# Two graph layers over 64 items: V's bias added to the rows of x_mid by GpSimd, and a new order of every engine's list

## The chip, the cores and the metric

One core of a Trainium2 chip. The metric is the device time of one execution in microseconds, the median of the runs shown.

## The reference

There are 64 items of 128 rows and 384 columns (x), each with a 128 x 128 adjacency matrix. The computation has two residual blocks:

```python
h = jnp.maximum(_layernorm(x, axis=-1), 0.0)
x = x + _L0_gnn_ref(h, adj, ...)      # two layers, below
h = jnp.maximum(_layernorm(x, axis=-1), 0.0)
x = x + _L1_gnn_ref(h, adj, Wq, bq, Wk, bk, Wv, bv, beta)
```

Each of the two layers of the first block computes `u = h h^T / sqrt(384)`, a softmax over it, multiplies it by the adjacency, divides by the row sum, and takes `ctx = upper(attn) @ (h Wl + bl) + diag(attn) * (h Ws + bs) + lower(attn) @ (h Wr + br)`; then a normalisation with gain and shift, and a relu. The second block is attention with 12 heads of 32 columns: q, k, v with biases, scores plus beta times the adjacency, masked where that is zero, a softmax, and `probs @ v`. The rows of the probabilities sum to one, so v's bias comes out of the attention as bv itself.

## The kernel before

An item fills the 128 partitions. Matmul operands are split into two fp16 halves (high and low), and a product is three matmuls: high by high, high by low, low by high. A projection (`project_rows`, line 288) is thus nine matmuls of 384 columns into one PSUM bank; `project_columns` (line 305) makes q and k transposed in 27 matmuls of 128 columns each; `similarity` (line 314) is nine matmuls of 128 columns; `context` (lines 320 and 321) is two fp32 matmuls; `scores_of` (line 328) and `apply_probs` (line 337) use the array in groups of 32 rows or columns. `project_values` puts one more matmul ahead of V's nine (line 294): a matrix of 1/64 by a matrix that holds the high half of the bias in 64 partitions and the low half in the others, which starts the sum in V's bank with the bias.

The work is a software pipeline. Every engine has a function `step(t, on)`, called for t = 0 to 75, and `if on[k]` means: do this entry for item t - k. One call with all entries on is a round here. Inside a step each engine has its own list of entries, written out by hand, and runs it in order; engines meet only at semaphores (`wait_ge`). A wait written under `if not all(on)` is done only in the first and last steps, and is implied by others in the middle. The k of an entry is counted per engine, so only differences on one engine compare. Most tiles have two buffers, x_mid four. Eight PSUM banks are shared by all steps, and many of TensorE's waits are for a bank to be read out.

The names, by engine. Numbers 0 and 1 are the two layers.

- TensorE: similarity 0 and 1, LEFT, RIGHT and SELF projections of both layers, the transposes of delta (lines 408 and 380), context 0 and 1, Q and K, scores, V, apply_probs.
- VectorE: u_max (reduce), mask_delta (line 620), proj (adding the bias to a projection: L730, L768 and others), ctx (combining context and self part: L695, L782), scaled and o_rows or y_rows (normalisation: L762, L816, L804, L654), x_mid (first block's sum, L675), low halves (L617), low halves of k and q (L630), scores pieces (L636, three for each of four groups of heads, with the running maximum), low halves of the probabilities (L663, L719, L746, L789), v's low half (L823), out's low half (L750), and the final three passes on y_out (L799, L643, L658: add the halves, multiply by 1/sum, add x_mid).
- ScalarE: high halves (relu), the exponentials (L459), Square sums for the variances (sq_junk), row sum of x (sum_junk, L586), the negative maxima (u_nbias, s_nbias), copies out of PSUM.
- GpSimd: variances and the power -1/2 (var_eps, rstd), h_rows (L887, L910), masks of the transposed delta (L836, L838), its diagonal (L842), denominators, adj_cut (L919).
- SyncE: all loads and stores, and the DMA transposes of fp16 halves: hT for three places, probsT for four groups of heads, and out. Its queue too is one list in order.

In TensorE's list the round goes: similarity 1, RIGHT1, context 0, K, Q, LEFT1, LEFT0, transpose 1, apply_probs, SELF1, RIGHT0, scores, transpose 0, context 1, V, similarity 0, SELF0.

Of the kernel before, what the change touches and what calls it, by code (L numbers as in the profile page):

```python
# [31 lines left out]
def graph_block_program(nc: bass.Bass, x, adj, wl, bl, ws, bs, wr, br, ln_w, ln_b,  # L32
# [45 lines left out]
    x_mid = [sb(f"x_mid_{s}", [128, D]) for s in range(3)]  # L78
# [13 lines left out]

    bv_part, bv_ones = sb("bv_part", [128, D], F16), sb("bv_ones", [128, 128], F16)
# [20 lines left out]
    x_mid.append(late[6])  # L114
# [5 lines left out]

# [10 lines left out]
    h_made, o_made, y_made, x_mid_made = sem("h_made", 2), sem("o_made"), sem("y_made"), sem("x_mid_made")  # L131
# [30 lines left out]
    def slots(t):  # L162
        return [(t - k) % 2 for k in range(13)]
# [19 lines left out]
    def _(sp):  # L183
# [29 lines left out]
        def step(t, on):  # L213
            n, p = counts(t, (2, 3, 4, 5, 6, 8, 10, 11, 12)), slots(t)
# [5 lines left out]
            if on[11]:  # L220
                sp.wait_ge(p_lo_made[3], n[11])
                transpose_probs(probsT[p[11]], prob_halves[p[11]], 3, pT_landed[3][p[11]])
            if on[3]:
                if not all(on):
                    sp.wait_ge(low_made[0], n[3])
                sp.wait_ge(proj_done[0][SELF], n[5])
                transpose_halves(hT[0][p[3]], halves[0][p[3]], hT_landed[0][p[3]])
            if is_step(t, 3):
                load_biases(0)
                load_norm_constants(0)  # L230
            if is_step(t, 4):
# [5 lines left out]
            if is_step(t, 5):  # L237
# [3 lines left out]
            if on[2] and t >= 4:  # L241
                sp.wait_ge(delta_made[0], n[4])
                sp.dma_start(adj_in[0][p[2]][:, :], rows_of(adj, t - 2)).then_inc(adj_loaded[0][p[2]], 16)
            if on[12]:
                if not all(on):
                    sp.wait_ge(y_out_made, n[12])
                sp.dma_start(rows_of(out, t - 12), y_out[p[12]][:, :]).then_inc(out_stored[p[12]], 16)
            if on[10]:
                if not all(on):
                    sp.wait_ge(p_lo_made[1], n[10])  # L250
                transpose_probs(probsT[p[10]], prob_halves[p[10]], 1, pT_landed[1][p[10]])
            if on[6]:
                sp.wait_ge(low_made[1], n[6])
                transpose_halves(hT[1][p[6]], halves[1][p[6]], hT_landed[1][p[6]])
            if on[6] and t >= 8:
                sp.wait_ge(adj_bias_made, n[8])
                sp.dma_start(adj_in[2][p[6]][:, :], rows_of(adj, t - 6)).then_inc(adj_loaded[2][p[6]], 16)
            if on[0] and t >= 2:
                if not all(on):
                    sp.wait_ge(h_made[0], n[2])  # L260
                sp.dma_start(x_in[0][p[0]][:, :], rows_of(x, t)).then_inc(x_loaded[0][p[0]], 16)
            if on[10]:
                sp.wait_ge(p_lo_made[2], n[10])
                transpose_probs(probsT[p[10]], prob_halves[p[10]], 2, pT_landed[2][p[10]])
# [3 lines left out]
            if on[8]:  # L268
                sp.wait_ge(low_made[2], n[8])
                transpose_halves(hT[2][p[8]], halves[2][p[8]], hT_landed[2][p[8]])  # L270
            if on[6]:
                sp.dma_start(adj_in[1][p[6]][:, :], rows_of(adj, t - 6)).then_inc(adj_loaded[1][p[6]], 16)
                sp.dma_start(x_in[1][p[6]][:, :], rows_of(x, t - 6)).then_inc(x_loaded[1][p[6]], 16)
            if on[10]:
                transpose_probs(probsT[p[10]], prob_halves[p[10]], 0, pT_landed[0][p[10]])
# [8 lines left out]
    def _(pe):  # L284
        def project_rows(dst, h, n, done):
            for k in range(KT):
                for a, b in ((HI, HI), (HI, LO), (LO, HI)):
                    last = nc.tensor.matmul(dst[:, 0:D], h[:, a, k, :], w_part[b][:, n, k, :],  # L288
                                            start=(k == 0 and (a, b) == (HI, HI)),
                                            stop=(k == KT - 1 and (a, b) == (LO, HI)))  # L290
            last.then_inc(done, 1)

        def project_values(dst, h, done):
            nc.tensor.matmul(dst[:, 0:D], bv_ones[:, :], bv_part[:, :], start=True, stop=False)  # L294
            for k in range(KT):
                for a, b in ((HI, HI), (HI, LO), (LO, HI)):
                    last = nc.tensor.matmul(dst[:, 0:D], h[:, a, k, :], w_part[b][:, VW, k, :], start=False,  # L297
# [44 lines left out]
        def step(t, on):  # L342
            n, loads, p = counts(t, (2, 3, 5, 6, 7, 8, 9)), dma_counts(t, (1, 5, 7, 9)), slots(t)
            if on[5]:
                if not all(on):
                    pe.wait_ge(s_made[0], n[8])
                pe.wait_ge(hT_landed[1][p[5]], loads[5])
                similarity(bank[2], hT[1][p[5]], u_done[1])
                if is_step(t, 5):
                    pe.wait_ge(w_lo_made, SPLIT_ORDER.index(3 + RIGHT) + 1)  # L350
                pe.wait_ge(s_made[2], n[8])
                project_rows(bank[7], hT[1][p[5]], 3 + RIGHT, proj_done[1][RIGHT])
            if on[3]:
                if not all(on):
                    pe.wait_ge(proj_biased[0][RIGHT], n[3])
                pe.wait_ge(dT_made[0], n[3])
                context(bank[6], deltaT[0][p[3]], proj[0][p[3]], ctx_done[0])
            if on[7]:
                if is_step(t, 7):
                    pe.wait_ge(w_lo_made, SPLIT_ORDER.index(KW) + 1)  # L360
                pe.wait_ge(hT_landed[2][p[7]], loads[7])
                pe.wait_ge(proj_biased[0][SELF], n[3])
                project_columns(bank[5], hT[2][p[7]], KW, k_done)
                if is_step(t, 7):
                    pe.wait_ge(w_lo_made, SPLIT_ORDER.index(QW) + 1)
                pe.wait_ge(e_made[0], n[2])
                project_columns(bank[3], hT[2][p[7]], QW, q_done)
            if on[5]:
                if is_step(t, 5):
                    pe.wait_ge(w_lo_made, SPLIT_ORDER.index(3 + LEFT) + 1)  # L370
                if not all(on):
                    pe.wait_ge(ctx_made[1], n[6])
                project_rows(bank[0], hT[1][p[5]], 3 + LEFT, proj_done[1][LEFT])
            if on[2]:
                if is_step(t, 2):
                    pe.wait_ge(w_lo_made, SPLIT_ORDER.index(LEFT) + 1)
                project_rows(bank[1], hT[0][p[2]], LEFT, proj_done[0][LEFT])
            if on[5]:
                pe.wait_ge(delta_made[1], n[5])
                nc.tensor.transpose(bank[4][:, 0:S], delta[1][p[5]][:, :], ident[:, :]).then_inc(dT_done[1], 1)  # L380
            if on[9]:
                pe.wait_ge(pT_landed[1][p[9]], loads[9])
                pe.wait_ge(pT_landed[2][p[9]], loads[9])
                pe.wait_ge(pT_landed[3][p[9]], loads[9])
                pe.wait_ge(pT_landed[0][p[9]], loads[9])
                pe.wait_ge(ctx_made[0], n[3])
                apply_probs(bank[6], p[9], pv_done)
            if on[5]:
                if is_step(t, 5):
                    pe.wait_ge(w_lo_made, SPLIT_ORDER.index(3 + SELF) + 1)  # L390
                pe.wait_ge(k_made, n[7])
                project_rows(bank[5], hT[1][p[5]], 3 + SELF, proj_done[1][SELF])
            if on[2]:
                if is_step(t, 2):
                    pe.wait_ge(w_lo_made, SPLIT_ORDER.index(RIGHT) + 1)
                pe.wait_ge(dT_copied[1], n[5])
                project_rows(bank[4], hT[0][p[2]], RIGHT, proj_done[0][RIGHT])
            if on[7]:
                pe.wait_ge(q_made, n[7])
                scores_of([bank[2], bank[3], bank[7], bank[1]], qT[p[7]], kT[p[7]], s_done)  # L400
            if on[2]:
                if is_step(t, 2):
                    pe.wait_ge(fills_made, 1)
                if not all(on):
                    pe.wait_ge(delta_made[0], n[2])
                    pe.wait_ge(ctx_made[0], n[3])
                pe.wait_ge(oT_lo_made, n[9])
                nc.tensor.transpose(bank[6][:, 0:S], delta[0][p[2]][:, :], ident[:, :]).then_inc(dT_done[0], 1)  # L408
            if on[5]:
                if not all(on):  # L410
                    pe.wait_ge(proj_biased[1][LEFT], n[5])
                pe.wait_ge(dT_made[1], n[5])
                context(bank[0], deltaT[1][p[5]], proj[1][p[5]], ctx_done[1])
            if on[7]:
                if is_step(t, 7):
                    pe.wait_ge(w_lo_made, SPLIT_ORDER.index(VW) + 1)
                    pe.wait_ge(w_lo_made, 9 + 1)
# [540 lines left out]
```

## Time and profile before

| | us |
|---|---|
| median of 3 runs | 1262.38 (1261.5 to 1262.44) |
| profiled execution, its own time | 1262.06 |
| its span, first to last instruction | 1260.3 |
| TensorE busy | 1210.5 |
| VectorE busy | 1144.0 |
| ScalarE busy | 1020.2 |
| GpSimd busy | 610.9 |

The span is what the trace covers; the profiled execution's own time is 1.8 us longer. PE is TensorE, PEld its weight loads, DVE VectorE, ACT ScalarE, POOL GpSimd, SPq SyncE's queue. Busy time counts every instruction's length once. L288 is line 288 of the kernel. Starts of successive instructions can lie closer than their lengths, because they are pipelined.

### The profile page before, as it was taken

The numbers are of one execution on the slowest core, as the hardware profiler recorded it, in microseconds if no ns is written. First come the engines' busy times: TensorE is split into PE (matmuls) and PEld (weight loads), VectorE is DVE, ScalarE is ACT, GpSimd is POOL, SyncE is SP. The second block draws the span as 40 slices with busy tenths as digits, with TensorE's granted clock in tenths as the row PEclk, the third lists the DMA queues.
The fourth block names the chain that finished last, engine by engine and source line by source line (L and its number), as shares of the span: only waits on it lengthen the run. The fifth ranks groups of instructions, "written<-read, shape, count | busy, mean of one in ns | idle before, by whom it ended". The sixth has DMA issues, their size and how long they took to land.

```text
span 1260.3 us, 39655 instructions
## 1 busy us (share of the span) xinstructions
PE 1210.5 (96%) x13952; PEld 829.3 (66%) x13952; DVE 1144.0 (91%) x4234; ACT 1020.2 (81%) x4366; POOL 610.9 (48%) x1353
## 2 busy tenths in 40 slices
PE   5899999999999999999999999999999999999973
PEld 3566676666666676676666667666667667667652
DVE  3878999999999999999999999999999999999995
ACT  5668888888888888888888888888888888877884
POOL 2465545545445455455455554554544545543420
PEclk8899999999999999999999999999999999999996
DMA  9445666676766766675676566566676676666565
GB/s 269 106 78 105 137 128 124 133 130 124 129 131 122 127 130 131 121 144 117 125 134 127 123 136 129 121 135 127 127 129 132 121 129 129 131 110 122 120 116 105
DMA packets 471224, 161.09 MB, mean 128 GB/s; under 512 B 417009, under 2 KB 471025, under 8 KB 471025
## 3 DMA queue, kind: packets, MB, share of 16 engines
q1 hardware_dynamic: 469824, 156.79, 63.2%
q8 instruction: 110, 1.80, 0.6%
q10 hardware_dynamic: 1200, 1.77, 0.4%
q14 instruction: 90, 0.73, 0.2%
HBM read 45.22 MB, written 12.58 MB: 46 GB/s over the span
## 4 chain that ended last, share of the span: by engine, by line
PE 92%; DVE 3%; DMA 2%; SPq 1%; ACT 1%; issue 0%; DVEq 0%
PE bank L288 44%; PE bank L305 15%; PE bank L297 7%; PE bank L320 7%; PE bank L321 6%; PE bank L314 5%; PE bank L337 3%; PE bank L328 3%; PE bank L408 1%; DMA x_in<-in_x 1%; PE bank L294 1%; DVE scores L636 1%; DMA hT<-halves 1%; PE bank L380 1%; DMA probsT<-prob_halves 0%; DVE w_lo L613 0%
## 5 line engine op out<-in xcount | busy, mean ns | idle before, releaser
L288 PE MATMUL bank<-w_hi,hT 128*128 128x384 f16 x2304 | 608.0, 328 | 0.6 <-DVE s_max L636 0.5
L288 PE MATMUL bank<-w_lo,hT 128*128 128x384 f16 x1152 | 377.6, 328 | 0.0
L288 PEld LDWEIGHTS bank<-w_hi,hT 128*128 128x128 f16 x2304 | 226.4, 98 | 142.3 <-issue 3.7
L459 ACT ACTIVATE probs<-scores,s_nbias 128x128 f32<-128x128 f32 x768 | 297.0, 390 | 0.0
L305 PE MATMUL bank<-hT,w_hi 128*128 128x128 f16 x2304 | 203.1, 221 | 7.1 <-DMA hT<-halves 7.1
L305 PEld LDWEIGHTS bank<-hT,w_hi 128*128 128x128 f16 x2304 | 181.6, 99 | 29.7 <-issue 13.5
L305 PE MATMUL bank<-hT,w_lo 128*128 128x128 f16 x1152 | 199.3, 221 | 0.0
L636 DVE CUSTOM_DVE_ANT_0 scores<-bank,adj_bias 128x128 f32<-128x128 f32 x768 | 171.9, 285 | 4.1
L288 PEld LDWEIGHTS bank<-w_lo,hT 128*128 128x128 f16 x1152 | 113.3, 98 | 59.8 <-issue 2.5
L459 ACT ACTIVATION_READ_ACCUMULATOR probs<-scores,s_nbias 128x1 f32 x768 | 146.7, 191 | 0.0
L842 POOL TENSOR_SCALAR_AFFINE_SELECT diag_only<-delta 128x128 f32<-128x128 f32 x128 | 40.7, 318 | 157.2 <-DVE delta_sum L620 157.0
L305 PEld LDWEIGHTS bank<-hT,w_lo 128*128 128x128 f16 x1152 | 113.7, 99 | 0.0
L320 PE MATMUL bank<-proj,deltaT 128*128 128x384 f32 x256 | 105.2, 493 | 4.3 <-DVE proj L768 4.3
L321 PE MATMUL bank<-proj,deltaT 128*128 128x384 f32 x256 | 104.2, 489 | 0.0
L297 PE MATMUL bank<-w_hi,hT 128*128 128x384 f16 x384 | 104.1, 326 | 0.0
L836 POOL TENSOR_SCALAR_AFFINE_SELECT deltaT<-deltaT 128x128 f32<-128x128 f32 x128 | 37.6, 294 | 130.3 <-ACT deltaT L567 104.2
L314 PE MATMUL bank<-hT 128*128 128x128 f16 x1152 | 86.2, 220 | 10.8 <-DMA hT<-halves 10.8
L314 PEld LDWEIGHTS bank<-hT 128*128 128x128 f16 x1152 | 75.7, 99 | 27.3 <-DMA hT<-halves 10.8
L730 DVE TENSOR_TENSOR proj<-bank,bias 128x384 f32<-128x384 f32 x64 | 35.7, 558 | 59.6 <-PE bank L288 59.6
L558 ACT ACTIVATE s_nbias<-s_max 128x3 f32<-128x3 f32 x64 | 13.1, 204 | 89.5 <-DVE s_max L636 89.5
L857 POOL TENSOR_SCALAR var_eps<-sq_sum 128x1 f32<-128x1 f32 x64 | 35.9, 561 | 97.2 <-ACT sq_junk L516 97.1
L617 DVE SCALAR_TENSOR_TENSOR halves<-h_rows,halves 128x384 f16<-128x384 f32 x128 | 70.3, 549 | 9.9 <-ACT halves L495 9.9
(133 smaller groups left out, 3160.6 us busy)
## 6 DMA issues: line engine op xcount, KB each, us to landing
x_in<-in_x SPq DMA_DIRECT2D x128, 192.0 KB, 2.6
adj_in<-in_adj SPq DMA_DIRECT2D x192, 64.0 KB, 2.0
out<-w_room SPq DMA_DIRECT2D x64, 192.0 KB, 2.3
probsT<-prob_halves SPq DMA_TRANSPOSE x256, 3.1
hT<-halves SPq DMA_TRANSPOSE x192, 2.6
w_room<-w_room SPq DMA_TRANSPOSE x64, 2.7
w_room<-in_L_gnn_Wl ACTq DMA_DIRECT2D x1, 576.0 KB, 4.5
w_room<-in_L_gnn_Wr ACTq DMA_DIRECT2D x1, 576.0 KB, 6.2
```

The costliest lines, as they stand in the source:

```text
L288: last = nc.tensor.matmul(dst[:, 0:D], h[:, a, k, :], w_part[b][:, n, k, :], start=(k == 0 and (a, b) == (HI, HI)), stop=(k == KT - 1 and ...
L297: last = nc.tensor.matmul(dst[:, 0:D], h[:, a, k, :], w_part[b][:, VW, k, :], start=False, stop=(k == KT - 1 and (a, b) == (LO, HI)))
L305: last = nc.tensor.matmul(dst[:, m * S:(m + 1) * S], w_part[a][:, n, k, m * 128:(m + 1) * 128], h[:, b, k, :], start=(k == 0 and (a, b) == ...
L314: last = nc.tensor.matmul(dst[:, 0:S], h[:, a, k, :], h[:, b, k, :], start=(k == 0 and (a, b) == (HI, HI)), stop=(k == KT - 1 and (a, b) = ...
L320: nc.tensor.matmul(dst[:, 0:D], dT[:, 0, :], prj[:, LEFT, :], start=True, stop=False)
L321: nc.tensor.matmul(dst[:, 0:D], dT[:, 1, :], prj[:, RIGHT, :], start=False, stop=True).then_inc(done, 1)
L328: last = nc.tensor.matmul(dst[r][:, k * S:(k + 1) * S], q[a][quad, k, :], k_[b][quad, k, :], start=((a, b) == (HI, HI)), stop=((a, b) == ( ...
L337: last = nc.tensor.matmul(dst[r * HD:(r + 1) * HD, k * S:(k + 1) * S], v_half[s][a][:, h * HD:(h + 1) * HD], probsT[s][:, r, b, k, :], sta ...
L459: last = nc.scalar.activation(probs[s][:, r, k, :], scores[s][:, r, k, :], ACT.Exp, bias=s_nbias[s][:, r, k:k + 1], scale=A_SCALE, accum_o ...
L617: nc.vector.scalar_tensor_tensor(h[:, LO, :], src[:, :], 0.0, h[:, HI, :], ALU.max, ALU.subtract).then_inc(made, 1)
L636: last = nc.vector.tensor_tensor_reduce(out=scores[s][:, r, k, :], in0=b[:, k * S:(k + 1) * S], in1=adj_bias[s][:, :], scale=1.0, scalar=- ...
L842: nc.gpsimd.affine_select(out=dst[:, :], in_=d[:, :], compare_op=ALU.is_equal, fill=0.0, base=0, pattern=[[-1, 128]], channel_multiplier=1 ...
```

## The change

- The bias matmul goes, with its two constant tiles, their memset and the two one-time splits; V is a plain `project_rows`.
- GpSimd adds the loaded bias rows (bv_rows) to x_mid and writes x_bv, 128 x 384 fp32, once per item, right behind h_rows 1. VectorE's last pass on y_out adds x_bv in place of x_mid. x_mid now has two buffers, x_bv four (three of them in the room of the raw weights, which is why its first use waits for w_lo_made).
- Every engine's list is in a new order, with new banks and waits to match. Numbers of entries per round are otherwise the same.

TensorE's new round: similarity 0 (bank 5), transpose 1 (bank 0), SELF1 (7), SELF0 (6), Q (0), RIGHT0 (4), K (2), context 1 (5), context 0 (7), similarity 1 (1), RIGHT1 (0), scores (2, 5, 7, 4), LEFT1 (6), apply_probs (3), transpose 0 (0), V (1), LEFT0 (2).

VectorE's new round, from the entry that waits for the scores: scores pieces of group 0, mask_delta 1, pieces of group 2, group 1, y_rows, low half of probabilities 1, proj LEFT1, x_mid, probabilities 0, pieces of group 3, o_summed, proj LEFT0, u_max 0, probabilities 3, low half 0, scaled 0, out's low half, multiply y_out, v's low half, proj SELF0, proj SELF1, adj_bias, add x_bv, mask_delta 0, o_rows, reciprocal, q's low halves, proj RIGHT0, ctx 1, k's low halves, ctx 0, u_max 1, low half 2, probabilities 2, low half 1, proj RIGHT1, scaled 1.

ScalarE's new round: u_nbias 1, probabilities' high half 0, exponential of u 1, high half 1, exponentials 3, s_nbias 0, Square 0, high half 3, out's high half, copy of transposed delta 0, neg_mean 0, high half of h 0, s_nbias 2, sum_junk (x load), exponentials 0, copy of transposed delta 1, u_nbias 0, v's high half, Square 2, exponentials 2, exponential of u 0, Square 3, diagonal 0, q's high halves, s_nbias 1, neg_mean 2, diagonal 1, k's high halves, s_nbias 3, high half 2, high half of h 1, exponentials 1, neg_mean 1, high half of o, Square 1.

GpSimd's new round: h_rows 1, x_bv, var_eps 1, var_eps 3, diagonal 0, rstd 3, rstd 1, h_rows 0, var_eps 0, denominators 1 and 0, masks 1 and 0, adj_cut, var_eps 2, rstd 0, diagonal 1, rstd 2.

SyncE's new round: transpose of halves 2, adjacency loads 1 and 0, transpose of probabilities 2, x load 0, probabilities 1 and 0, halves 1, halves 0, probabilities 3, out's transpose, out's store, x load 1, adjacency load 2.

The diff, cut to the lines on the bias:

```diff
-    x_mid = [sb(f"x_mid_{s}", [128, D]) for s in range(3)]
+    x_mid = two("x_mid", [128, D])
+
+    x_bv = [sb("x_bv_0", [128, D])]
...
-    bv_part, bv_ones = sb("bv_part", [128, D], F16), sb("bv_ones", [128, 128], F16)
...
-    x_mid.append(late[6])
+    x_bv += late[6:9]
...
-        def project_values(dst, h, done):
-            nc.tensor.matmul(dst[:, 0:D], bv_ones[:, :], bv_part[:, :], start=True, stop=False)
...
-                project_values(bank[4], hT[2][p[7]], v_done)
+                pe.wait_ge(e_made[1], n[7])
+                project_rows(bank[1], hT[2][p[10]], VW, v_done)
...
-        def split_bv():
-            nc.scalar.activation(bv_part[:, :], bv_rows[:, :], ACT.Copy, scale=W_SCALE).then_inc(w_hi_made, 1)
...
-                nc.vector.tensor_tensor(y_out[p[10]], y_out[p[10]], x_mid[(t - 10) % 4][:, :], ALU.add).then_inc(y_out_made, 1)
+                dve.wait_ge(att_made, n[11])
+                nc.vector.tensor_tensor(y_out[p[11]], y_out[p[11]], x_bv[(t - 11) % 4][:, :], ALU.add).then_inc(y_out_made, 1)
...
+            if on[11]:
+                pool.wait_ge(neg_mean_made[2], n[11])
+                pool.wait_ge(rstd_made[2], n[11])
+                nc.gpsimd.tensor_scalar(h_rows[1][p[11]][:, :], x_mid[p[11]][:, :], neg_mean[2][p[11]][:, :], rstd[2][p[11]][:, :],
+                                        ALU.add, ALU.mult).then_inc(h_made[1], 1)
+            if on[12]:
+                if is_step(t, 12):
+                    pool.wait_ge(att_consts_loaded, 16 * N_ATT_CONSTS)
+                    pool.wait_ge(w_lo_made, 9)
+                pool.wait_ge(y_out_made, n[16])
+                nc.gpsimd.tensor_tensor(x_bv[(t - 12) % 4][:, :], x_mid[p[12]][:, :], bv_rows[:, :], ALU.add).then_inc(x_bv_made, 1)
+            if on[10]:
+                pool.wait_ge(sq_sum_made[1], n[10])
...
-        nc.gpsimd.memset(bv_ones[:, :], 1.0 / 64).then_inc(memsets_made, 1)
```

## Rows read from the trace of the kernel before

**Rows 1.** The page, busy time: engine, us, share of the span, instructions.
```profile
PE 1210.5 (96%) x13952; PEld 829.3 (66%) x13952; DVE 1144.0 (91%) x4234; ACT 1020.2 (81%) x4366; POOL 610.9 (48%) x1353
```

**Rows 2.** Busy time by stretch of the span, then granted clock, DMA share, GB/s.
```profile
600.00:800.00 200.00, 200.00 (x2333) 136.58 (x2332) 188.05 (x708) 166.65 (x724) 102.60 (x227) 1.00 0.65 128
...
1220.00:1240.00 20.00, 12.08 (x237) 9.51 (x234) 15.13 (x75) 16.04 (x68) 1.92 (x3) 0.91 0.60 102
```

**Rows 3.** The chain that ended last: steady passes of line 305, first, one, last.
```profile
129.28 3.02 PE bank L305 x54
...
596.94 3.02 PE bank L305 x54
...
1139.43 3.01 PE bank L305 x54
```

**Rows 4.** TensorE in one steady round: start us, length, line, tiles.
```profile
606.31 0.33 PE L288 MATMUL bank<-w_hi,hT 128*128 128x384 f16 x1
606.57 0.23 PE L328 MATMUL bank<-kT_hi,qT_hi 32*128 32x128 f16 x4
...
607.35 0.81 PE L320 MATMUL bank<-proj,deltaT 128*128 128x384 f32 x2
...
608.64 0.33 PE L294 MATMUL bank<-bv_part,bv_ones 128*128 128x384 f16 x1
608.80 0.33 PE L297 MATMUL bank<-w_hi,hT 128*128 128x384 f16 x1
```

**Rows 5.** VectorE in the same round; in brackets, idle time before and its releaser.
```profile
599.68 0.86 DVE L630 SCALAR_TENSOR_TENSOR kT_lo<-bank,bqk,kT_hi 128x128 f16<-128x128 f32 x3
600.46 0.55 DVE L617 SCALAR_TENSOR_TENSOR halves<-h_rows,halves 128x384 f16<-128x384 f32 x1
...
602.92 0.56 DVE L730 TENSOR_TENSOR proj<-bank,bias 128x384 f32<-128x384 f32 x1 [0.98 <-PE bank L288]
...
607.30 0.29 DVE L636 CUSTOM_DVE_ANT_0 scores<-bank,adj_bias 128x128 f32<-128x128 f32 x1
...
607.52 0.29 DVE L636 CUSTOM_DVE_ANT_0 scores<-bank,adj_bias 128x128 f32<-128x128 f32 x1
...
611.99 0.61 DVE L804 SCALAR_TENSOR_TENSOR ctx<-ctx,rstd,shift 128x384 f32<-128x384 f32 x1
612.52 0.55 DVE L810 TENSOR_TENSOR proj<-bank,bias 128x384 f32<-128x384 f32 x1
612.98 0.61 DVE L816 SCALAR_TENSOR_TENSOR ctx<-ctx,neg_mean,gain 128x384 f32<-128x384 f32 x1
```

**Rows 6.** GpSimd in the same round.
```profile
612.48 0.66 POOL L910 TENSOR_SCALAR h_rows<-x_in,neg_mean,rstd 128x384 f32<-128x384 f32 x1
...
614.17 1.05 POOL L919 TENSOR_SCALAR adj_bias<-adj_in 128x128 f32<-128x128 f32 x1
```

**Rows 7.** Waits from 200 to 1150 us: total us, times, longest us.
```profile
POOL var_eps L901 <- ACT sq_junk L578: 82.2, 51, 1.9
```

**Rows 8.** The x load of line 261, 200 to 1150 us.
```profile
DMA to landing us min/median/max: 2.5/2.6/4.4
```

**Rows 9.** The chain near the start: start us, us, what.
```profile
21.25 6.97 DMA x_in<-in_x
...
31.30 3.87 DVE w_lo L613 x3
...
56.80 0.50 PE bank L314 x9
```

**Rows 10.** The chain from 1165 us to the end.
```profile
1184.87 0.20 DVE scores L636
...
1212.58 0.48 DVE halves L617
...
1225.23 0.48 DVE halves L617
...
1237.12 0.20 DVE scores L636
```

More of the change, by code:

```diff
@@ L240, in step @@
                 load_attention_constants()
[L241 to L247, printed above, removed]
             if on[10]:
                 if not all(on):
[L250 to L264, printed above, removed]
+                    sp.wait_ge(p_lo_made[3], n[10])
+                transpose_probs(probsT[p[10]], prob_halves[p[10]], 3, pT_landed[3][p[10]])
             if on[11]:
@@ L342, in step @@
         def step(t, on):
[L343 removed]
+            n, loads, p = counts(t, (4, 5, 7, 8, 10, 11, 13)), dma_counts(t, (4, 7, 10, 12)), slots(t)
+            if on[4]:
+                pe.wait_ge(hT_landed[0][p[4]], loads[4])
+                pe.wait_ge(s_made[1], n[11])
+                similarity(bank[5], hT[0][p[4]], u_done[0])
+            if on[8]:
+                if not all(on):
+                    pe.wait_ge(delta_made[1], n[8])
+                pe.wait_ge(dT_copied[0], n[5])
+                nc.tensor.transpose(bank[0][:, 0:S], delta[1][p[8]][:, :], ident[:, :]).then_inc(dT_done[1], 1)
+                if is_step(t, 8):
+                    pe.wait_ge(w_lo_made, SPLIT_ORDER.index(3 + SELF) + 1)
+                if not all(on):
+                    pe.wait_ge(s_made[2], n[11])
+                project_rows(bank[7], hT[1][p[8]], 3 + SELF, proj_done[1][SELF])
@@ L344, in step @@
+            if on[8]:
+                if not all(on):
+                    pe.wait_ge(proj_biased[1][LEFT], n[8])
+                pe.wait_ge(dT_made[1], n[8])
+                pe.wait_ge(e_made[0], n[4])
+                context(bank[5], deltaT[1][p[8]], proj[1][p[8]], ctx_done[1])
             if on[5]:
                 if not all(on):
-                    pe.wait_ge(s_made[0], n[8])
-                pe.wait_ge(hT_landed[1][p[5]], loads[5])
-                similarity(bank[2], hT[1][p[5]], u_done[1])
@@ L349, in step @@
-                if is_step(t, 5):
+                    pe.wait_ge(proj_biased[0][LEFT], n[5])
+                pe.wait_ge(dT_made[0], n[5])
+                pe.wait_ge(proj_biased[1][SELF], n[8])
+                context(bank[7], deltaT[0][p[5]], proj[0][p[5]], ctx_done[0])
+            if on[7]:
+                if not all(on):
+                    pe.wait_ge(v_made, n[11])
+                pe.wait_ge(hT_landed[1][p[7]], loads[7])
+                similarity(bank[1], hT[1][p[7]], u_done[1])
+                if is_step(t, 7):
@@ L378, in step @@
[L378 to L387, printed above, removed]
@@ L403, in step @@
+            if on[4]:
+                if is_step(t, 4):
                     pe.wait_ge(fills_made, 1)
                 if not all(on):
[L405 to L413, printed above, removed]
@@ new lines, in step @@
+            if on[9]:
+                if is_step(t, 9):
+                    act.wait_ge(w_lo_made, 9)
+                act.wait_ge(s_nbias_made[2], n[9])
+                exp_scores(2, p[9], p_made[2])
+            if on[2]:
+                act.wait_ge(u_nbias_made[0], n[2])
+                nc.scalar.activation(e_rows[0][p[2]][:, :], bank[5][:, 0:S], ACT.Exp, bias=u_nbias[0][p[2]][:, :],
+                                     scale=U_SCALE, accum_out=e_sum[0][p[2]][:, :]).then_inc(e_made[0], 1)
@@ new lines, in step @@
+            if on[3]:
+                dve.wait_ge(high_made[1], n[3])
+                low_half(o_rows[p[3]], halves[1][p[3]], low_made[1])
+            if on[4]:
+                if is_step(t, 4):
+                    dve.wait_ge(biases_scaled, 2)
+                dve.wait_ge(proj_done[1][RIGHT], n[4])
+                nc.vector.tensor_tensor(proj[1][p[4]][:, RIGHT, :], bank[0][:, 0:D], bias3[:, 1, RIGHT, :],
+                                        ALU.add).then_inc(proj_biased[1][RIGHT], 1)
```

768 lines of the change are left out of this document (378 added, 390 removed).

## The prediction

> **What bounds the kernel now.** I read the page's busy times first [rows 1], then the busy time by stretch [rows 2], the chain that ended last in order of time [rows 3, 9, 10], and one steady round of each engine [rows 4 to 6]. TensorE is busy 96% of the span, and in the middle 200.00 of 200 us, while VectorE has 188.05 and ScalarE 166.65. No wait of TensorE shows there: it paces the kernel. Line 305 comes again every (1139.43 - 129.28)/54 = 18.706 us [rows 3]; that is the round, in which each engine does one item's worth of every step. VectorE idles 6% of it, and its one large wait is 0.98 us, for TensorE [rows 5]. TensorE is not full at the ends: the chain then waits for loads and for the weights' low halves [rows 9], and in the last 60 us it is VectorE's and latency's (TensorE 12.08 of 20 us) [rows 2, 10]. The trace to judge is thus: 64 items of TensorE work, a fill and a drain.
>
> **The bias matmul goes.** It starts at 608.64 and the next matmul at 608.80, 0.1625 us per 384-column matmul [rows 4] (nine steps of it give 1.46 for a projection). One per item, in the open on the engine that paces: 64 x 0.1625 = -10.4 us. The round becomes 18.54 us. Its one-time helpers (two splits of the bias, one memset), each one 384-column pass or less, stand in the fill beside other work: 0, at best -1.
>
> **TensorE's new order.** The groups are the same, so the round's length changes only through what stands next to what. A full-array group followed by the 32-row scores costs 606.57 - 606.31 - 0.16 = 0.10 us [rows 4], and I take the way back for the same. Before and after there are four such switches per round (into and out of scores and apply_probs), so 0; one switch more or dearer would be 64 x 0.10 = +6, one cheaper -6.
>
> **VectorE in the new order.** Removed: nothing per round; its 188.05/200 x 18.71 = 17.6 us stay, leaving 0.9 of 18.54; by start-to-start times (0.46 for a 384-column pass, 0.53 for one with two SBUF inputs and a column scalar, 0.21 for one of twelve scores pieces, 0.78 for three low halves of k [rows 5]) it is 17.4 and 1.1. I laid TensorE's groups end to end (0.5 for a similarity [rows 9], 1.3 for a context [rows 4], 1.5 for a projection, K or Q, 0.6 for scores) from similarity 0 at 0: SELF1 0.7, SELF0 2.2, Q 3.6, RIGHT0 5.1, K 6.6, context 1 8.1, context 0 9.4, similarity 1 10.7, RIGHT1 11.2, scores 12.7, LEFT1 13.3, apply_probs 14.8, transpose 0 15.4, V 15.6, LEFT0 17.1. VectorE's scores piece 0 can start at 13.5 (now 0.73 behind the scores' start [rows 4, 5]); the 26 entries from there to proj RIGHT0 need 13.0 us, so it stands at the combining of context 1 at 26.5 to 27.0, while context 1 is done at 18.54 + 9.4 = 27.9 and seen 0.2 later. All of its slack, 1.1 us, becomes this one wait. Ten entries later (4.4 us) it is back at the scores, at 14.0. Checking TensorE against that: k's low half is ready 1.8 us before the scores want it, context 0's bank 1.3 us before, scores piece 0 out of its bank 2.4 us before LEFT0, context 1 combined long before similarity 0. TensorE meets no wait: 0.
>
> **ScalarE, SyncE.** ScalarE's work is 166.65/200 of 18.71 = 15.6; it has 2.9 us of slack. Walked through in the same way, its waits fall at dT_copied[1], u_nbias[0] (0.8 each) and k_hi (1.6). One new tight place: the x load of the next item is issued behind two transposes at about 15.7, and its reader sum_junk would run at 17.0. With a landing of 2.6 us [rows 8] it waits some 1.3 us each round, taken out of the two 0.8 us waits behind it: 0 for the span. At 4.4, the longest, q_hi comes 0.5 late and VectorE's wait absorbs it. SyncE keeps its 14 issues per round, which leave it waiting in both orders. The probability transposes, moved ahead of the out transpose, land 6 us or more before apply_probs: 0.
>
> **GpSimd's new add.** 128 x 384 with two SBUF inputs is not in the trace. Below: the same tile with one input, 0.66; above: the dearest rate, 1.05 for 128 columns, times three, 3.2 [rows 6]. I take 1.0, nearest to the same shape. It stands behind h_rows 1, which is done at about 25.6, and in front of var_eps 1, whose squares come at 31.0; GpSimd waited 82.2/51 = 1.6 us for them before too [rows 7]. Even 3.2 fits the 5.4 us gap: 0. Its wait for y_out_made falls just before (24.9), with the same cover. VectorE's final add is unchanged, reading x_bv. GpSimd's rstd 1, behind five small instructions, is ready some 1 us before VectorE's y_rows; that is its tightest.
>
> A rule speaks against this. The rows: h_rows ran 612.48 to 613.14 on GpSimd; VectorE's line 816, two SBUF inputs, started at 612.98 inside it and took its usual 0.61 [rows 5, 6], so no hold shows. The Trainium skill, SBUF — State Buffer, Who interferes with whom, says that a VectorE instruction with two SBUF inputs and a GpSimd instruction that reads SBUF exclude each other for a whole instruction. By that rule, this trace not agreeing, the new add could hold one VectorE instruction per round; that result is the rival below. In my layout the add lies beside q's low half and proj RIGHT0, which read PSUM.
>
> **Fill and drain.** The new order lets TensorE run further ahead before the first scores: one item more of RIGHT0, SELF0, RIGHT1, both similarities, both contexts, one transpose: 3 x 1.46 + 2 x 0.5 + 2 x 1.3 + 0.1 = 8.1 us later scores of item 0. The same work is then missing in the drain. That now takes 1237.12 - 1184.87 = 52.3 us for four items [rows 10], bound by VectorE, then by the loop low half, transpose, K and Q, low halves, scores, next low half, 12.65 us [rows 10]. In the new order that low half stands ahead of the scores in VectorE's list, so the loop is about 2.1 us shorter, 10.5, for the last two items, and the two before take VectorE 13.1 and 12.2: 46.3, 6.0 less. The two items before these take 1184.87 - (1139.43 + 607.30 - 596.94) = 35.1 us now [rows 3, 5, 10]; in the new order VectorE has 16.3 and 14.6 of work left: 4.2 less. After the last scores nothing I find differs. In the fill, x loads sit one item later behind the weights (6.97 us for one to land, 3.87 for the low halves [rows 9]), but TensorE has ctx 0 and RIGHT0 of item 1 to do meanwhile; I count 0, bounds -3 and +4. Together 8.1 - 10.2 + 1 (rounded up for latencies not walked) = -1, bounds -5 and +5.
>
> **Sum.** 1260.3 - 10.4 - 1 = 1248.9 span. The profiled execution took 1262.06, 1.8 around its span, and the median is 0.3 more: 1251.0 us.
>
> **Rivals.** (1) Switches on TensorE dearer by one per round, +6 to +10: 1257 to 1261. For: neighbours are new, and a transpose next to apply_probs has an fp32 weight load. Against: counts are equal. (2) The shared port: VectorE held once a round for the add, 0.66 to 1.3 us, against 1.1 of slack. At 1.3, 0.2 too much in 57 rounds: +11, 1262, no change. Against: [rows 5, 6]. (3) The other side, slower: the x load. It decides from a landing of about 5.8 us, where ScalarE's v_hi, behind sum_junk and exp 0, holds VectorE longer than 1.1 us; each further 0.1 costs 57 x 0.1 = 5.7. At 6.5: 57 x 0.7 = +40, 1291. For: the issue is now right behind two transposes, and one load took 6.97 beside the weights [rows 9]. Against: 4.4 is the longest of 48 in steady state [rows 8]. (4) The drain gives its part and the fill costs nothing: 1244.
>
> **Chances.** Forecast 0.72, own range 1246.5 to 1256.5; (1) 0.09, (2) 0.06, (3) 0.08, (4) 0.05. 0.2% is 2.5 us, about what a measurement can tell. Slower: (3), 0.08. Within: (2) and the upper third of (1), 0.09. Faster: 0.83. The range of 8 in 10 leaves out (3), (2) and half of (4): 1246 to 1259.
>
> **What would show it.** Line 305's distance 18.54 (+-0.03); TensorE fully busy in 200 to 1150; no VectorE wait over 0.3 per round but for TensorE's context 1, near 1.1; ScalarE waiting about 1.3 at sum_junk for the x load; the add near 1.0 us with GpSimd idle behind it; first scores some 8 us later than now, the last four items' scores within 47 us. I am wrong if TensorE shows waits in the middle, or if fill and drain move the end by over 5 us.

## The result and the profile after

The changed kernel takes 1257.84 us (median of 7 runs, 1256.08 to 1258.83) beside 1262.21 for the kernel before on the same chip (7 runs, 1260.99 to 1262.44): a ratio of 0.9966, with a 95% interval of 0.9957 to 0.9976. It is faster, by 4.4 us where 11.3 was forecast. The time lies in the range, but most of the gain is missing.

The page's busy times after, in the form of [rows 1]:

```profile
PE 1203.5 (96%) x13888; PEld 823.3 (66%) x13888; DVE 1143.6 (91%) x4233; ACT 1010.6 (80%) x4365; POOL 766.8 (61%) x1416
```

TensorE has the 64 bias matmuls less, VectorE is unchanged. GpSimd grew by 155.9 us, of which the 64 adds are only 64.

Busy time by stretch (us, then PE, PEld, DVE, ACT and POOL, granted clock, DMA share, GB/s), to be read against [rows 2]:

```profile
600.00:800.00 200.00, 199.72 (x2348) 137.09 (x2350) 188.50 (x704) 167.86 (x739) 129.46 (x237) 1.00 0.66 128
1220.00:1240.00 20.00, 11.90 (x236) 8.80 (x240) 17.05 (x78) 17.76 (x79) 1.02 (x1) 0.76 0.66 133
```

TensorE still paces, but 0.28 us are missing in the first stretch, where before there was not one gap. In the second the granted clock is 0.76, where it was 0.91: near both ends of the span TensorE is part of the time at 1.2 GHz in place of 2.4, in every kernel here, and not for equally long. From 46 us on, to about 1200, it is at 2.4 throughout.

To see where the time went I cut each span at three events that both kernels have: the first matmul of the scores of item 0, of item 57 and of item 63. TensorE's timeline (start, length, line), the kernel before:

```profile
83.51 0.23 PE L328 MATMUL bank<-kT_hi,qT_hi 32*128 32x128 f16 x4
...
1149.06 0.23 PE L328 MATMUL bank<-kT_hi,qT_hi 32*128 32x128 f16 x4
...
1236.24 0.23 PE L328 MATMUL bank<-kT_hi,qT_hi 32*128 32x128 f16 x4 [1.26 <-DVE qT_lo L630]
```

And after:

```profile
91.39 0.23 PE L318 MATMUL bank<-kT_hi,qT_hi 32*128 32x128 f16 x4
...
1151.49 0.23 PE L318 MATMUL bank<-kT_hi,qT_hi 32*128 32x128 f16 x4
...
1230.60 0.23 PE L318 MATMUL bank<-kT_hi,qT_hi 32*128 32x128 f16 x4 [1.88 <-DVE kT_lo L626]
```

With the ends of the spans (1260.3 and 1256.3) this gives the first two lines of the table below. The fill takes 7.9 us more, the 57 rounds in the middle 5.5 less, the drain (from item 57's scores to item 63's) 8.1 less, and the tail behind the last scores 1.6 more. The sum is -4.0, the difference of the spans.

The middle is all at full clock. Fill and drain are not, and this has to be kept apart from what an edit does. The mark of it is Q and K of one item, 54 matmuls, 3.02 us long in the chain [rows 3]. In the kernel before the chain has them at the last two items so:

```profile
1216.39 4.83 PE bank L305 x54
...
1229.55 4.83 PE bank L305 x54
```

That is 1.8 us more each time, for the same work.

| kernel | fill | middle | drain | tail | span |
|---|---|---|---|---|---|
| before | 83.5 | 1065.6 | 87.2 | 24.1 | 1260.3 |
| after | 91.4 | 1060.1 | 79.1 | 25.7 | 1256.3 |
| old_order_no_bias | 82.3 | 1056.3 | 85.6 | 24.1 | 1248.2 |
| old_order_gpsimd_add | 82.3 | 1056.3 | 88.6 | 24.2 | 1251.4 |
| old_order_add_later | 82.2 | 1056.3 | 85.0 | 24.2 | 1247.8 |
| new_order_k_first | 92.0 | 1056.6 | 79.0 | 26.1 | 1253.6 |
| new_order_x_load_first | 89.3 | 1058.9 | 79.1 | 25.7 | 1252.9 |
| new_order_both | 89.8 | 1055.6 | 78.0 | 25.7 | 1249.1 |
| new_order_both_late_store | 90.4 | 1055.6 | 77.7 | 26.4 | 1250.1 |

In the middle a round was to become 18.54 us. It became 18.603, start of scores to start of scores, and three of the rounds were longer: 18.75, 19.04 and 19.26. Two views show why. First TensorE in a steady round, around the contexts:

```profile
606.15 0.22 PE L295 MATMUL bank<-hT,w_lo 128*128 128x128 f16 x1
606.20 0.86 PE L310 MATMUL bank<-proj,deltaT 128*128 128x384 f32 x2
606.90 0.81 PE L311 MATMUL bank<-proj,deltaT 128*128 128x384 f32 x2
607.55 0.81 PE L310 MATMUL bank<-proj,deltaT 128*128 128x384 f32 x2
608.20 0.81 PE L311 MATMUL bank<-proj,deltaT 128*128 128x384 f32 x2
```

Line 310 of context 1 stands right behind K's 128-column matmuls (line 295). It is 0.86 us long where the other three fp32 passes have 0.81, and the next one starts 0.70 us after it, where context 0's two start 0.65 apart. That is 0.05 of the 0.06 us per round.

Second, the waits from 200 to 1150 us (total, times, longest):

```profile
POOL var_eps L863 <- ACT sq_junk L602: 156.1, 51, 3.8
...
ACT sum_junk L522 <- DMA x_in<-in_x: 102.9, 49, 3.6
...
DVE ctx L773 <- PE bank L311: 41.3, 51, 1.5
...
DVE ctx L754 <- POOL rstd L914: 10.9, 26, 0.5
```

The forecast waits are there: VectorE stands 41.3/51 = 0.81 us a round at context 1 (near 1.1 was forecast), ScalarE 102.9/49 = 2.1 at sum_junk for the x load (1.3 was forecast). There is one more that the forecast did not have: GpSimd's rstd 0 (line 914) is late for VectorE's o_rows (line 754) in 26 rounds, by 0.5 us at most. The rstd 1 that I had called the tightest is not among the waits.

The x load (line 231) over the same stretch:

```profile
DMA to landing us min/median/max: 2.5/2.8/4.7
```

It lands hardly later than in [rows 8], but it is now issued behind two transposes, and when anything ahead of it or the load itself is slow, ScalarE stands 3.4 to 3.6 us. The copy of transposed delta (line 531) behind sum_junk then comes late for TensorE's Q (line 295), which is to overwrite that bank. SyncE's queue (start, length of the issue), ScalarE and TensorE in the longest round:

```profile
948.03 2.68 SPq L204 DMA_TRANSPOSE probsT<-prob_halves  x1
950.75 0.58 SPq L231 DMA_DIRECT2D x_in<-in_x  x1
```

```profile
954.21 0.52 ACT L522 ACTIVATE sum_junk<-x_in 128x384 bf16<-128x384 f32 x1 [3.61 <-DMA x_in<-in_x]
...
955.89 0.25 ACT L531 ACTIVATE deltaT<-bank 128x128 f32<-128x128 f32 x1
```

```profile
956.29 0.27 PE L295 MATMUL bank<-hT,w_hi 128*128 128x128 f16 x2 [0.50 <-ACT deltaT L531]
```

Here the load landed 3.46 us after its start, but the transpose ahead of it held the queue for 2.68 us, where it takes 1.21 in most rounds. In the round of 19.04 us it is the other way about: the transpose took 1.21 and the load, from 688.40, reached ScalarE at 693.11, 4.7 us later.

The new add is as estimated, and GpSimd is idle behind it:

```profile
606.38 0.67 POOL L853 TENSOR_SCALAR h_rows<-x_mid,neg_mean,rstd 128x384 f32<-128x384 f32 x1 [0.19 <-POOL rstd L920]
607.01 1.00 POOL L860 TENSOR_TENSOR x_bv<-x_mid,bv_rows 128x384 f32<-128x384 f32 x1
610.56 0.78 POOL L863 TENSOR_SCALAR var_eps<-sq_sum,den 128x1 f32<-128x1 f32 x1 [2.56 <-ACT sq_junk L602]
```

Beside it VectorE runs proj RIGHT0 and, from 607.75, context 1, each with one SBUF tile and one PSUM bank, at their usual lengths:

```profile
606.56 0.54 DVE L767 TENSOR_TENSOR proj<-bank,bias 128x384 f32<-128x384 f32 x1
607.75 0.61 DVE L773 SCALAR_TENSOR_TENSOR ctx<-proj,diag,bank 128x384 f32<-128x384 f32 x1 [0.65 <-PE bank L311]
```

### The profile page after: what moved, and what is told of

Same layout as the page of the kernel before. It is cut to its first block and busy times, and to the rows that moved or that the text cites. A ratio compares the mean times of both kernels' runs of the same rounds, so it can differ in the third digit from the quotient of the medians.

```text
span 1256.3 us, 39831 instructions
## 1 busy us (share of the span) xinstructions
PE 1203.5 (96%) x13888; PEld 823.3 (66%) x13888; DVE 1143.6 (91%) x4233; ACT 1010.6 (80%) x4365; POOL 766.8 (61%) x1416
## 5 line engine op out<-in xcount | busy, mean ns | idle before, releaser
L286 PE MATMUL bank<-w_lo,hT 128*128 128x384 f16 x1344 | 441.1, 328 | 0.0
L286 PEld LDWEIGHTS bank<-w_hi,hT 128*128 128x128 f16 x2688 | 267.9, 100 | 168.7 <-issue 4.8
L286 PEld LDWEIGHTS bank<-w_lo,hT 128*128 128x128 f16 x1344 | 132.2, 98 | 68.6 <-issue 1.5
L632 DVE CUSTOM_DVE_ANT_0 scores<-bank,adj_bias 128x128 f32<-128x128 f32 x768 | 175.9, 284 | 0.7 <-PE bank L318 0.7
L863 POOL TENSOR_SCALAR var_eps<-sq_sum,den 128x1 f32<-128x1 f32 x64 | 49.3, 770 | 190.2 <-ACT sq_junk L602 190.2
L834 POOL TENSOR_SCALAR_AFFINE_SELECT deltaT<-deltaT 128x128 f32<-128x128 f32 x128 | 64.5, 504 | 150.6 <-ACT deltaT L531 150.3
L522 ACT ACTIVATE sum_junk<-x_in 128x384 bf16<-128x384 f32 x64 | 33.4, 522 | 125.9 <-DMA x_in<-in_x 125.8
L830 POOL TENSOR_SCALAR den<-den 128x1 f32<-128x1 f32 x128 | 109.1, 853 | 13.3
L451 ACT ACTIVATE kT_hi<-bank,bqk 128x128 f16<-128x128 f32 x192 | 56.6, 365 | 54.6 <-PE bank L295 54.3
L773 DVE SCALAR_TENSOR_TENSOR ctx<-proj,diag,bank 128x384 f32<-128x384 f32 x64 | 39.2, 613 | 49.1 <-PE bank L311 49.1
```

Source lines behind the costliest of these rows:

```text
L451: last = nc.scalar.activation(dst[HI][:, m, :], b[:, m * S:(m + 1) * S], ACT.Identity, bias=bqk[:, j, m:m + 1])
L632: last = nc.vector.tensor_tensor_reduce(out=scores[s][:, r, k, :], in0=b[:, k * S:(k + 1) * S], in1=adj_bias[s][:, :], scale=1.0, scalar=- ...
L830: nc.gpsimd.tensor_scalar(d[:, 1:2], d[:, 0:1], d[:, 0:1], CTX_EPS * W_SCALE ** 2, ALU.mult, ALU.mult).then_inc(sq_made, 1)
L834: nc.gpsimd.affine_select(out=dT[:, 1, :], in_=dT[:, 0, :], compare_op=ALU.is_gt, fill=0.0, base=0, pattern=[[1, 128]], channel_multiplier=-1)
L863: nc.gpsimd.tensor_scalar(var_eps[1][p[10]][:, :], sq_sum[1][p[10]][:, :], 1.0 / D ** 3, den[1][p[10]][:, 1:2], ALU.mult, ALU.add).then_in ...
```

## The experiments

old_order_no_bias, old_order_gpsimd_add, new_order_k_first and new_order_x_load_first ran on one chip, where the kernel before took 1261.6 us (11 runs); old_order_add_later and the two called new_order_both on another, where it took 1262.35 (7 runs). The ratios are each to the kernel before on the same chip.

**old_order_no_bias.** The order of before; the bias matmul and its helpers are gone, and v's bias is left out of the computation. It prices the part that the forecast took as certain.

```diff
-            nc.tensor.matmul(dst[:, 0:D], bv_ones[:, :], bv_part[:, :], start=True, stop=False)
```

> The kernel before, its order untouched, with the bias matmul taken out and nothing in its place (v's bias is left out of the result). Theory (a matmul in the open on the engine that paces costs its spacing, 0.16 us, in every round): rounds of 18.544 us, 10.4 us less, about 1251.8 us. Rival (a round is set by something else, so the matmul was partly hidden): under 6 us less, over 1256 us. If the first holds, what the changed kernel lacks was lost by its new order or by GpSimd's add.

1250.33 us, ratio 0.9916 (0.9904 to 0.9928), span 1248.2. The round is 18.544, as forecast. The span is 12.1 us shorter, not 10.4: 9.2 in the middle, 1.3 in the fill and 1.6 in the drain. The matmul's are the 9.2, and 0.3 in the first two items of the drain. The fill holds none of the bias matmuls (the first starts at 85.58, behind the first scores). The matmuls of the two kernels start within 0.2 us of each other until 40.4 us, and by 42.7 the kernel before is 1.25 behind, for its clock. The stretch from 36 to 43 us, before and then without the matmul:

```profile
36.00:43.00 7.00, 6.24 (x17) 3.06 (x18) 6.14 (x13) 5.37 (x15) 3.64 (x10) 0.53 0.38 91
36.00:43.00 7.00, 6.11 (x27) 3.50 (x28) 6.14 (x13) 5.37 (x15) 3.66 (x10) 0.76 0.44 100
```

In the drain this kernel has one long pass of Q and K in its chain, where the kernel before had two:

```profile
1217.43 4.83 PE bank L303 x54
```

One pass at 1.8 us less covers the rest of the 1.6.

**old_order_gpsimd_add.** As before it, and GpSimd adds the bias rows to x_mid in place, right behind h_rows 1. This is the whole change of algorithm without the new order.

```diff
             if on[8]:
...
+                nc.gpsimd.tensor_tensor(x_mid[(t - 8) % 4][:, :], x_mid[(t - 8) % 4][:, :], bv_rows[:, :], ALU.add).then_inc(x_bv_made, 1)
```

> The kernel before in its own order, without the bias matmul, and with GpSimd adding the bias rows to x_mid in place, right behind h_rows 1. Theory (the add is covered, the new order costs the missing 6 us): as old_order_no_bias within 1 us, near 1252, and so faster than the changed kernel by some 6 us. Rival (the add takes its price from VectorE through the shared port, 0.1 us or more per round): 4 us or more above old_order_no_bias.

1253.19 us, ratio 0.9927 (0.9915 to 0.9938). That is 2.9 us above old_order_no_bias, between what the theory (1) and the rival (4) asked for. The rounds stay at 18.544; in the profiled execution the drain is 3.0 us longer than without the add. VectorE and GpSimd in one round:

```profile
600.21 1.31 DVE L751 SCALAR_TENSOR_TENSOR ctx<-ctx,neg_mean,gain 128x384 f32<-128x384 f32 x1
```

```profile
600.11 1.00 POOL L880 TENSOR_TENSOR x_mid<-x_mid,bv_rows 128x384 f32<-128x384 f32 x1
```

Here the add does meet a VectorE instruction with two SBUF inputs, and that one takes 1.31 us in place of 0.61. It does so in every round. The group of this line over 200 to 1130 us (count, busy us, mean ns, idle before) and, below it, the same line in the next kernel:

```profile
L751 DVE SCALAR_TENSOR_TENSOR ctx<-ctx,neg_mean,gain 128x384 f32<-128x384 f32 x50 | 65.6, 1311 | 0.0
```

**old_order_add_later.** The same, with the add moved behind the masks of layer 0, where VectorE runs scores pieces, which read PSUM.

```diff
                 mask_deltaT(deltaT[0][p[4]], dT_made[0])
+            if on[8]:
...
+                nc.gpsimd.tensor_tensor(x_mid[(t - 8) % 4][:, :], x_mid[(t - 8) % 4][:, :], bv_rows[:, :], ALU.add).then_inc(x_bv_made, 1)
```

> old_order_gpsimd_add with GpSimd's add moved from behind h_rows 1 to behind the masks of layer 0, where VectorE runs the scores pieces, which read PSUM and one SBUF tile. Theory (behind h_rows 1 the add holds VectorE's scaled 0, which has two SBUF inputs: 1311 ns in place of 608; the steady rounds have slack for that, the drain has not): scaled 0 back at about 608 ns, VectorE busy 1143 us in place of 1176, steady rounds 18.54 as before, the drain 3 us shorter: 1250.3 us, as old_order_no_bias. Rival (the 3 us are the add's own chain, x_mid to the final sum): 1253 us again, wherever it stands.

```profile
L751 DVE SCALAR_TENSOR_TENSOR ctx<-ctx,neg_mean,gain 128x384 f32<-128x384 f32 x50 | 30.5, 609 | 0.0
```

```profile
603.83 1.00 POOL L890 TENSOR_TENSOR x_mid<-x_mid,bv_rows 128x384 f32<-128x384 f32 x1
```

1249.82 us, ratio 0.9903 (0.9889 to 0.9918), span 1247.8. The hold is gone, 609 ns again: VectorE was held by the add, and it costs nothing in the middle, where VectorE has slack.

What the hold costs in the drain is less than the 3.6 us by which the drain is now shorter. From the scores of item 59 to those of item 61, all at full clock, it is 28.6 us with the add behind h_rows 1, and 27.4 with the add moved: 1.3 us. The last two items take 26.3 and 24.0, and there the clock differs. Q and K in the chain of old_order_gpsimd_add:

```profile
1207.43 4.83 PE bank L304 x54
1219.35 5.95 PE bank L304 x54
```

They are 4.7 us over two passes of 3.02; in old_order_add_later one pass is long, 4.78, which is 1.8 over. So 1.3 us of the drain go with the hold, and the rest with a clock that was at its lower level for longer; whether the hold has a part in that is not shown. The runs say the same: two of the six of old_order_gpsimd_add took 1250.45 and 1250.61, with a mean clock of 0.988, and the two slowest of old_order_no_bias 1252.65 and 1253.14, with 0.985.

This kernel beats both that the case began with; the add costs no time that shows beside old_order_no_bias.

**new_order_k_first.** The changed kernel, with K moved ahead of RIGHT0 on TensorE, so that context 1 stands behind 384-column matmuls.

```diff
-            if on[4]:
...
-                project_rows(bank[4], hT[0][p[4]], RIGHT, proj_done[0][RIGHT])
...
+            if on[4]:
...
+                project_rows(bank[4], hT[0][p[4]], RIGHT, proj_done[0][RIGHT])
```

> The changed kernel with K ahead of RIGHT0 in TensorE's list, so that context 1 stands behind a 384-column projection and no longer behind K's 128-column matmuls. Theory (the first fp32 weight load of context 1, which K's short matmuls do not cover, makes that step 0.70 us in place of 0.65): that step back at 0.65, rounds of 18.55 in place of 18.60, 2.5 to 3 us less: about 1255. Rival (the longer round comes from the two transposes and apply_probs): rounds stay at 18.60, about 1257.8.

1255.44 us, ratio 0.9946 (0.9934 to 0.9957). The round is 18.546, and the two passes of context 1, now behind a 384-column matmul of line 286, start 0.64 us apart again:

```profile
605.68 0.81 PE L310 MATMUL bank<-proj,deltaT 128*128 128x384 f32 x2
606.32 0.81 PE L311 MATMUL bank<-proj,deltaT 128*128 128x384 f32 x2
```

Two long rounds (19.11, 18.91) remain, as they should if the x load is their cause.

**new_order_x_load_first.** The changed kernel, with the x load of layer 0 at the head of SyncE's round.

```diff
+            if on[0] and t >= 2:
+                sp.dma_start(x_in[0][p[0]][:, :], rows_of(x, t)).then_inc(x_loaded[0][p[0]], 16)
             if on[8]:
...
-            if on[0] and t >= 2:
-                sp.dma_start(x_in[0][p[0]][:, :], rows_of(x, t)).then_inc(x_loaded[0][p[0]], 16)
```

> The changed kernel with the x load of the next item moved to the head of SyncE's round, ahead of the wait for low half 2 and the transposes. Theory (the 2.1 us wait of sum_junk per round is covered but for the rounds of 18.75, 19.04 and 19.26, where the load lands late): ScalarE's wait at sum_junk goes, all rounds are 18.60, 1 to 1.5 us less: about 1256.5. Rival (the late load also shortens nothing because another wait takes its place): 1257.8 with long rounds still there.

1255.46 us, ratio 0.995 (0.9938 to 0.9962). No round is longer than 18.61, ScalarE waits for no x load between 200 and 1150 us, and the middle is 1.2 us shorter. So the late x load is what made the rounds long, and the price of K ahead of context 1 shows alone: 18.603 in every steady round.

The fill is 2.1 us shorter as well, but not for the load that sum_junk had waited 2.56 us for at 81.30. TensorE's list is the same in both kernels, so it can be compared matmul by matmul. The changed kernel is 0.14 us behind at 29.3 us, 0.79 at 39.2 (both then stood for VectorE's delta_sum), 2.02 at 44.9, and still only 2.14 at the first scores. The stretch from 38 to 45 us, the changed kernel and then this one:

```profile
38.00:45.00 7.00, 5.82 (x25) 3.39 (x26) 4.32 (x11) 6.33 (x21) 4.00 (x10) 0.51 0.25 56
38.00:45.00 7.00, 6.60 (x38) 3.93 (x39) 5.54 (x12) 6.33 (x19) 4.01 (x10) 0.76 0.15 36
```

Some 1.2 us of the 2.1 thus stand where the clock is 0.51 against 0.76, and from 45 us to the first scores TensorE waits for nothing. Whether the place of the loads has a part in when the clock falls, or in the 0.65 us before, is not shown.

**new_order_both.** Both of these edits at once.

> new_order_k_first and new_order_x_load_first together. Theory (separate causes, so they add: 2.9 us of rounds, 1.2 us of long rounds and 2 us of fill): all rounds 18.546, first scores at 89.2 us, 1252.4 us. Rival (they share their gain): 1254 us or more.

1251.29 us, ratio 0.9911 (0.9894 to 0.9927), span 1249.1. In the middle the two gains add up: 4.5 us, where 3.5 and 1.2 came singly. The span is 7.2 shorter, where it was 2.7 and 3.4. The 1.1 on top is the drain's: the scores of the last two items stand 9.33 us apart, where they were 10.3 to 10.5 in the kernels with one edit. That is the clock again. The chain between these scores in new_order_x_load_first:

```profile
1216.76 1.15 PE bank L318 x36
1217.91 1.08 PE bank L327 x36
1218.99 2.99 PE bank L286 x9
1221.98 3.37 PE bank L295 x54
```

The same four groups take 0.84, 1.08, 2.51 and 3.03 here, 1.13 us less for the same work.

**new_order_both_late_store.** The same, and the store of item 60, which stands in SyncE's list among the last transposes, is put behind those of item 63. It looks for the 1.6 us that the tail lost.

```diff
-            if on[12]:
+            if on[12] and t != ITEMS + 8:
+                if t == ITEMS + 9:
+                    sp.wait_ge(y_out_made, n[12] - 1)
+                    sp.dma_start(rows_of(out, t - 13), y_out[1 - p[12]][:, :]).then_inc(out_stored[1 - p[12]], 16)
```

> new_order_both with the store of item 60 moved behind the transposes of item 63's probabilities in SyncE's last steps. Theory (from the last scores to the end the new order takes 25.7 us in place of 24.1 because SyncE issues eight transposes and one store in a row): that stretch 0.6 us shorter, 25.1. Rival (ScalarE's four exponentials set the last transposes): 25.5 to 25.7, no change.

One run, 1251.94 us, span 1250.1: the tail is 26.4 us, not shorter but 0.7 longer. Of these 0.7, 0.46 are again the clock: the last scores take 1.17 us in its chain, where they took 0.71. The chain near the end of the changed kernel shows what fills the tail, SyncE's queue:

```profile
1233.82 1.21 SPq L204
...
1239.07 0.58 SPq L267
...
1242.63 1.21 SPq L204
...
1243.90 2.85 DMA probsT<-prob_halves
```

Eight issues in one row, seven of them transposes at 1.2 to 1.3 us each, take 10.1 us from the low half of the probabilities at 1233.8 to the last transfer. In the old order (old_order_add_later) the chain breaks off the queue between two of them: its last two issues stand behind the wait for out's low half (the second is shown),

```profile
1234.11 1.29 SPq L204
...
1235.44 2.87 DMA probsT<-prob_halves
```

so that the last transfer starts 8.0 us after the first of the low halves (1227.48 to 1235.44), not 10.1. Without the store between them, the transposes do not get shorter in sum, and the store that was put off comes back as a wait: VectorE's next pass on y_out needs its buffer. The same chain of this kernel, behind the transposes:

```profile
1239.52 2.46 DMA out<-w_room
...
1242.07 0.56 DVE w_room L679
```

So the edit did not show that the store is what the tail lost, and it put a wait of its own into the chain. That SyncE's queue of transposes fills the tail is read from the chain, not proved by a run: moving out's transposes was not tried.

## Why the prediction was off, step by step

Against the forecast span of 1248.9 the profiled execution has 1256.3, 7.4 more. The table above splits it.

- **The bias matmul, -10.4.** The length and the steady round are right (18.544), and the 57 rounds of the middle pay in full, 9.2. The seven matmuls behind them were counted with the rest, 1.1 us, at a place where by the same prediction VectorE and latency pace. The first two items of the drain gain 0.3 (18.54 and 15.12 us against 18.71 and 15.28); items 60 and 61, still at full clock, take 27.1 against 26.5, and what the last two gain is the clock's. So the term was some 1 us too large. That old_order_no_bias has 12.1 less is luck with the clock for the other 2.9.
- **TensorE's new order, "0".** This step failed. The count of switches to the 32-row groups was right and each still costs 0.10, yet equal counts were not enough: what stands ahead of an fp32 group counts as well. Line 310 of context 1 behind K's short matmuls costs 0.06 us per round, 55 x 0.059 = 3.2 us, and K moved one place away gives it back (new_order_k_first). I had kept +6 as a bound and rival (1) for it, at a chance of 0.09; it was the right kind of thing at 0.6 of its price of 0.10 per round. That it is the fp32 weight load, for which a short matmul leaves no cover, fits the place and the length but was only argued: no run changed the width of those matmuls or the type of the load.
- **VectorE, "one wait, 1.1, at context 1".** Right: 0.81 us in every round there, and never once is TensorE waiting for VectorE in the middle.
- **The x load, "0 for the span".** This step failed too, and at less than my rival's threshold of 5.8. I had put the price on VectorE's slack behind v_hi and q_hi, but the copy of transposed delta, four instructions behind sum_junk, has a reader on TensorE with less room: Q overwrites its bank. A load that lands 4.7 us after its issue is enough, and so is one of 3.46 behind a transpose that holds the queue for 2.68; that an issue itself can be slow I had not counted. It costs 1.25 us in three rounds. The rival's transfer was thus the right one, but its reader was another, and the price 1.25 us and not 40.
- **GpSimd's add, 1.0 us, hidden.** Right in length (1.00 us) and, in the middle, in cost: no round is longer for it.
- **The shared port.** I took [rows 5, 6] as speaking against it. They don't: line 816 started at 612.98, but the instruction ahead of it ran until 612.52 + 0.55 = 613.07 and GpSimd's was over at 613.14, so the two met for 0.07 us at most. Where the overlap is whole, the hold is whole (1311 ns against 609). The Trainium skill, SBUF — State Buffer, Who interferes with whom, was right as to the mechanism: it has a VectorE instruction with two SBUF inputs and a GpSimd instruction that reads SBUF shut each other out. What kept it from costing in the changed kernel is the place of the add, beside instructions that read PSUM, as my layout had it; no run moved the add within the new order.
- **Fill +8.1, drain -10.2, +1 for latencies.** The fill has +7.9 against the kernel before and +9.1 against old_order_no_bias; the 1.25 between the two is the clock. The drain term failed: -8.1, where -10.2 and the 1.0 of six bias matmuls were counted. The two items before the last four take 30.7 us (30.9 forecast), the last four 48.4 where I had 46.3: the two that I had set by VectorE took 13.86 and 13.13, not 13.1 and 12.2, and the last two 10.92 and 10.46, not 10.5 each. VectorE waits 1.5 us in all in that drain, 0.6 at most at a time, so for the 1.7 of the first pair its work was more than I counted. The forecast took times in the drain as if all of it ran at one clock. The 12.65 us loop of the old one [rows 10] holds a pass of Q and K of 4.83 us, not 3.02, and the new one's last items run through such stretches too. What the two drains would differ by at one clock no run shows.
- **The tail, "nothing I find differs".** It is 1.6 us longer, and in the chain the last item's transposes now stand in one unbroken row in SyncE's queue. I had left SyncE out with "14 issues per round, which leave it waiting", which holds for the middle and not for the end.

Added up, what each part came out above its forecast: fill -0.2; middle +3.8 (3.2 + 1.25, less 0.7 for the second round, which is still a short one of 17.84 in the new order); drain +3.1 (2.1, and 1.0 for the bias matmuls); tail +1.8 (1.6, and one bias matmul). Less the 1 that I had added for latencies this is +7.5, and 0.1 of it is rounding.

Of the two halves of the change, taking the matmul out brings 12.1 us of span and the new order loses 8.1; by the ratios of the runs, 0.9916 and 0.9966, it loses 6.3. With its two faults mended the spans are 0.9 apart (1249.1 against 1248.2) and the ratios equal (0.9911 and 0.9916): its shorter drain (-7.6) only pays for its longer fill (+7.5) and tail (+1.6). The new order shows no gain in any kernel here.

## What to carry to other kernels

When a change joins a saving and a reordering, price the two by themselves: here the saving with GpSimd's add in the old order (old_order_add_later, 1249.82) beats the whole change (1257.84) by some 8 us. Before a difference at the ends is put down to an edit, look at the granted clock there, and compare the same matmuls one by one. For each entry that is moved on an engine's list, ask three things: what stands right ahead of it, who reads the result of every instruction queued behind its wait and with how much room (not only of the nearest), and what its queue looks like in the last round, when all waits fall together. A rule about a shared port is not refuted by two bars that overlap at the edge; look for an overlap longer than the instruction's own length, and put GpSimd's large instructions beside VectorE's reads of PSUM.

## What the runs showed of the hardware

- An fp32 matmul pass of 384 columns behind 128-column fp16 ones holds the next pass back by 0.05 us (0.70 against 0.65 start to start), and behind 384-column ones it does not.
- A VectorE pass of 384 columns with two SBUF inputs is held for 0.70 us by a GpSimd add of 1.00 us that began 0.10 earlier, while the add keeps its 1.00.
- TensorE's clock is at 1.2 GHz for part of the first 46 us and of the last 60 in every kernel here, among waits of TensorE, and at 2.4 between. At the lower clock the 54 matmuls of Q and K take 4.83 us in place of 3.02, and between kernels of like lists this moved the fill or the drain by 1.1 to 2.3 us.
- GpSimd's small instructions grew in the new order: the denominators' second step (line 830) takes 907 ns on average where it had 364 in the old one, and rstd 0 (line 914) 888 on average and up to 1.26 us. The groups of GpSimd, 200 to 1150 us, after:

```profile
L830 POOL TENSOR_SCALAR den<-den 128x1 f32<-128x1 f32 x102 | 92.5, 907 | 10.6
...
L914 POOL TENSOR_TENSOR rstd<-var_eps,neg_half 128x1 f32<-128x1 f32 x51 | 45.3, 888 | 4.1
```

and before:

```profile
L832 POOL TENSOR_SCALAR den<-den 128x1 f32<-128x1 f32 x102 | 37.2, 364 | 10.6
```

  In old_order_add_later GpSimd's busy time is 674.1, just the 64 adds more than before; in the changed kernel 92 us more than that. It cost nothing here but for o_rows' short waits. Whether these are holds by VectorE in the other direction was not separated: the spans of GpSimd are rough, and no run moved them alone.
